# Perceiver stack on 8 cores: another order of work at the opening of the first cross-attention, and 1/std applied behind four projections

## What was changed

At the opening x and the tables are issued from ScalarE's queue, ahead of the table load, and the rest is issued in another order on SyncE. x is normed ahead of the context's statistics; its gain and shift are applied by ScalarE when it reads the turned y. The lo part of the first key weights is made by GpSimd, one hi copy by ScalarE, and the later rounds of the context are interleaved with the first keys on TensorE. The first sine and cosine multiply, and the sign flip of the sine, are done by halves, and two of the first four swap transfers are issued by ScalarE.

At four norms (first attention, FFN, second attention, experts) y is only centred, and 1/std, made on 128 rows by two roots and one reciprocal, is applied where the projections are read. At three norms the turning of y stands ahead of the last three matmuls of the key units before it; fillers are taken out or made fewer. The shift b_o is added to x ahead of time, so that the gained norm of the second cross-attention writes the new x.

```diff
+def norm_roots(a, n):
+
+    a.wait_ge(n.var_ready, n.nth)
+    a.activation(n.std, n.var, ACT.Sqrt, bias=EPS)
+    a.activation(n.twin, n.var, ACT.Sqrt, bias=EPS).then_inc(n.std_ready, 1)
 
 
...
+def norm_centre(v, n, src, dst):
+    v.wait_ge(n.var_ready, n.nth)
+    v.tensor_scalar(dst, src, n.mean, None, ALU.subtract).then_inc(n.normed, 1)
+
+
+def norm_inverse(v, n):
+    v.wait_ge(n.std_ready, n.nth)
+    v.reciprocal(n.rstds, n.stds).then_inc(n.normed, 1)
+
...
+def norm_gained(v, chain, n, src, dst, gain, shift, to=None):
     v.wait_ge(n.var_ready, n.nth)
     v.scalar_tensor_tensor(out=dst, in0=src, scalar=n.mean, in1=gain, op0=ALU.subtract, op1=ALU.mult)
     v.wait_ge(n.std_ready, n.nth)
     chain(v.reciprocal(n.rstd, n.std))
-    v.scalar_tensor_tensor(out=dst, in0=dst, scalar=n.rstd, in1=shift, op0=ALU.mult, op1=ALU.add).then_inc(n.normed, 1)
+    v.scalar_tensor_tensor(out=dst if to is None else to, in0=dst, scalar=n.rstd, in1=shift, op0=ALU.mult,
+                           op1=ALU.add).then_inc(n.normed, 1)
 
 
 def norm_turn(pe, k, n, src, bank):
-    pe.wait_ge(n.normed, n.nth)
+    pe.wait_ge(n.normed, n.nth_normed)
     for d in range(KD):
         last = pe.transpose(bank[:, d * N:(d + 1) * N], src[:, d * P:(d + 1) * P], k.ident[0:N, 0:N])
     last.then_inc(n.turned, 1)
...
+def centred_vector(v, chain, k, n, bank):
 
     norm_stats(v, chain, n, k.x[:, :])
-    norm_plain(v, chain, n, k.x[:, :], k.y[:, :])
+    norm_centre(v, n, k.x[:, :], k.y[:, :])
+    norm_inverse(v, n)
     norm_copy(v, n, bank, k.yT[:, :, :])
 
...
+def cross0_swap(engine, k, j, quads):
+    c = k.c0
+    for quad in quads:
+        to, of = 32 * quad, 32 * (quad ^ 1)
+        engine.dma_start(c.kr[j % 2][to:to + 32, :], c.ks[j % 2][of:of + 32, :]).then_inc(c.swapped[j % 2], 16)
+
+
...
+    def key_weights(part, done):
         cols = slice(part * HALF, part * HALF + HALF)
         sp.dma_start(k.stream.at("wk0", KD)[:, :, cols], i.wk0.rearrange("p (k n) -> p k n", k=KD)[:, :, cols]).then_inc(done, 16)
+
+    key_weights(0, c.early_loaded)
+    sp.dma_start(c.sin, i.sin).then_inc(c.angles_loaded, 16)
+    sp.dma_start(c.cos, i.cos).then_inc(c.angles_loaded, 16)
     k.stream.next += 1
+    k.stream.load(sp)
+    key_weights(1, k.stream.loaded["a"])
+    k.stream.load(sp)
     sp.dma_start(k.rows0[:, :, :], i.rows0).then_inc(k.rows0_loaded, 16)
-    sp.dma_start(c.cos, i.cos).then_inc(c.angles_loaded, 16)
-    sp.dma_start(c.sin, i.sin).then_inc(c.angles_loaded, 16)
-    k.stream.load(sp, 2)
 
     for j in range(PAIRS):
         sp.wait_ge(c.sined, j + 1)
...
-            sp.dma_start(c.kr[j % 2][to:to + 32, :], c.ks[j % 2][of:of + 32, :]).then_inc(c.swapped[j % 2], 16)
+        cross0_swap(sp, k, j, range(2) if j == 0 else range(4))
         if j == 1:
...
+    pool.wait_ge(c.wk_hi, 1)
+    cross0_weights_lo(pool, k, 0)
     pool.wait_ge(c.turned_lo, CTX0_ROUNDS)
     for u in range(1, PAIRS // 2):
...
+    def deviations_inverted(part):
         t = parts[part]
         v.wait_ge(c.std_ready, part + 1)
         chain(v.reciprocal(c.rstd[:, t], c.std[:, t]))
-        for u in range(t.start, t.stop):
+
...
     def parts_of_round(r):
 
-        v.wait_ge(c.gained, r + 1)
-        chain(v.tensor_copy(k.hiT[:, :, round_cols(r)], k.gainedT[r % 2]))
+        if r == 1:
+            v.wait_ge(c.gained, 3)
+        else:
+            v.wait_ge(c.gained, 1 if r == 0 else r + 2)
+            chain(v.tensor_copy(k.hiT[:, :, round_cols(r)], k.gainedT[r % 2]))
         v.tensor_tensor(k.loT[:, :, round_cols(r)], k.gainedT[r % 2], k.hiT[:, :, round_cols(r)].bitcast(F32),
                         ALU.subtract).then_inc(c.turned_lo, 1)
 
+    v.wait_ge(k.x_loaded, 16)
+    norm_stats(v, chain, q.n, k.x[:, :])
+    norm_plain(v, chain, q.n, k.x[:, :], k.y[:, :])
     statistics(0)
-    normed_rows(0)
+    deviations_inverted(0)
+    normed_rows(range(0, 4))
     statistics(1)
     parts_of_round(0)
-    normed_rows(1)
-    v.wait_ge(k.x_loaded, 16)
-    norm_stats(v, chain, q.n, k.x[:, :])
+    deviations_inverted(1)
+    normed_rows(range(4, 6))
     parts_of_round(1)
-    v.wait_ge(c.wk_hi, 1)
-    cross0_weights_lo(v, k, 0)
-    v.wait_ge(k.rows0_loaded, 16)
-    norm_gained(v, chain, q.n, k.x[:, :], k.y[:, :], k.rows0[:, 0, :], k.rows0[:, 1, :])
+    normed_rows(range(6, 8))
     parts_of_round(2)
     parts_of_round(3)
...
     def multiply(j):
-        v.wait_ge(c.keys, j + 1)
+        v.wait_ge(c.keys, j + 2)
         need(v, c.scored, j - AHEAD0 + 1)
-        if j == 0:
-            v.wait_ge(c.angles_loaded, 32)
-            v.wait_ge(c.signed, 1)
         for to, by, done in ((c.ks[j % 2], c.sin, c.sined), (c.kc[j % AHEAD0], c.cos, c.multiplied)):
             if j in (1, 3):
...
+    def multiply_first():
+        for half in range(2):
+            part = slice(half * HALF, half * HALF + HALF)
+            v.wait_ge(c.keys, half + 1)
+            v.wait_ge(c.signed, half + 1)
+            last = v.tensor_tensor(c.ks[0][:, part], keys0_half(k, 0, half), c.sin[:, part], ALU.mult)
+            if half == 1:
+                last.then_inc(c.sined, 1)
+            last = v.tensor_tensor(c.kc[0][:, part], keys0_half(k, 0, half), c.cos[:, part], ALU.mult)
+        last.then_inc(c.multiplied, 1)
+
     def rope(j):
...
+    multiply_first()
     multiply(1)
+    rope(0)
     query_blocks(v, k, q)
-    rope(0)
...
+    a.dma_start(k.x[:, :], k.i.x).then_inc(k.x_loaded, 16)
+    a.dma_start(k.tables[:, :], k.i.tables).then_inc(k.tables_loaded, 16)
...
+    for d in range(KD):
+        last = a.activation(k.yT[:, d, :], k.psD[:, d * N:(d + 1) * N], ACT.Identity, scale=k.table("gl0")[:, d:d + 1],
+                            bias=k.table("bl0")[:, d:d + 1])
+    last.then_inc(q.n.copied, 1)
     gain(0)
+    gain(1)
     deviations(1)
-    gain(1)
-    norm_root(a, q.n, 1.0 + EPS, EPS * EPS)
     weights_hi(0)
+    a.wait_ge(c.gained, 2)
+    a.activation(k.hiT[:, :, round_cols(1)], k.gainedT[1], ACT.Copy).then_inc(c.gained, 1)
     gain(2)
     gain(3)
+
+    a.wait_ge(c.angles_loaded, 32)
+    for half in range(2):
+        for quad in (1, 3):
+            rows, cols = slice(32 * quad, 32 * quad + 32), slice(half * HALF, half * HALF + HALF)
+            last = a.activation(c.sin[rows, cols], c.sin[rows, cols], ACT.Copy, scale=-1.0)
+        last.then_inc(c.signed, 1)
+    a.wait_ge(c.sined, 1)
+    cross0_swap(a, k, 0, range(2, 4))
     weights_hi(1)
-
-    a.wait_ge(c.angles_loaded, 32)
-    for quad in (1, 3):
-        rows = slice(32 * quad, 32 * quad + 32)
-        last = a.activation(c.sin[rows, :], c.sin[rows, :], ACT.Copy, scale=-1.0)
-    last.then_inc(c.signed, 1)
     query_scale(a, k, q)
     for part in range(2):
         tiles = slice(part * KT // 2, (part + 1) * KT // 2)
...
     c, q, w = k.c0, k.q0, k.c0.w
     pe.wait_ge(k.constants, 1)
-    for r in range(CTX0_ROUNDS):
+    norm_turn(pe, k, q.n, k.y, k.psD)
+
+    def context_turn(r):
         for t in range(2):
             pe.wait_ge(c.normed, 2 * r + t + 1)
             for d in range(KD):
                 last = pe.transpose(round_bank(k, r)[:, d, t * P:(t + 1) * P], k.raw[:, 2 * r + t, d * P:(d + 1) * P], k.ident[:, :])
         last.then_inc(c.turned, 1)
-        if r == 1:
-            keep_clock(pe, k, k.psE, 10)
-        if r == CTX0_ROUNDS - 1:
-            keep_clock(pe, k, k.psE, 6)
+
+    keep_clock(pe, k, k.psE, 6)
+    context_turn(0)
+    context_turn(1)
+    keep_clock(pe, k, k.psE, 10)
+    context_turn(2)
+    keep_clock(pe, k, k.psE, 1)
 
     def keys(j, halves=range(2)):
         need(pe, c.multiplied, max(0, j - 1) if j <= AHEAD0 + 1 else j)
         if j == 1:
-            pe.wait_ge(c.gained, 3 + halves.start)
+            pe.wait_ge(c.gained, 4 + halves.start)
         if j % 2 == 0:
             pe.wait_ge(c.wk_lo, j // 2 + 1)
         cols = slice(j * P, (j + 1) * P)
...
                 pe.wait_ge(c.turned_lo, 2 * half + 2)
             part = slice(P + half * HALF, P + half * HALF + HALF)
             for d in range(KD):
+                if j == 0 and half == 0 and d == KD - 1:
+                    context_turn(3)
                 last = three(pe, keys0_half(k, j, half), (c.wkh[:, d, cols], c.wkl[:, d, cols]),
                              (k.hiT[:, d, part], k.loT[:, d, part]), d == 0, d == KD - 1)
-        if halves.stop == 2:
+        if j == 0 or halves.stop == 2:
             last.then_inc(c.keys, 1)
 
...
     keys(0, range(0, 1))
     keys(1, range(0, 1))
-    norm_turn(pe, k, q.n, k.y, k.psD)
     keys(0, range(1, 2))
     keys(1, range(1, 2))
     query_project_tensor(pe, k, q, "wq0")
-    keep_clock(pe, k, k.psB, 3)
+    keys(2, range(0, 1))
     query_turn_tensor(pe, k, q)
-    keys(2)
+    keys(2, range(1, 2))
     pe.wait_ge(q.blocks, q.nth)
     wv = k.stream.at("wv0", KD)
...
 
-def keys1_make(pe, k, count):
+def keys1_make(pe, k, count, amid=None):
 
     c = k.p1
     for u in range(c.made, c.made + count):
...
```

(102 more changed lines are left out.)

26 lines of the change are left out of this document (10 added, 16 removed).

## The program it belongs to

```python
# layer 0
x = x + cross_attention(norm(norm(x)) * g + b, norm(ctx) * g + b)  # 16 heads of 64, rope on keys
x = x + differential_attention(norm(x))                 # 16 heads, causal, group norm, Wc
h = silu(norm(x) @ w1 * s1) * (norm(x) @ w2 * s2)       # ternary weights, 1024 wide
x = x + (gelu(gelu(h @ h1 * s) @ h2 * s) @ w3 * s3)
# layer 1
x = x + norm(cross_attention(norm(x) * g + b, [norm(x), norm(ctx)])) * g_o + b_o
q, kv = norm(x) @ Wq + bq, norm(x) @ Wkv + bkv
x = x + multi_query_attention(q, kv) @ Wo               # 8 heads of 128
x = x + experts(norm(x))      # sigmoid routing of 32 experts, top 8, shared expert; dense here
```

## Baseline

| what | value |
|---|---|
| median of 3 runs | 267.64 us (267.36 to 268.7) |
| the profiled execution's own time | 268.49 us |
| its span, slowest core | 266.7 us (all cores 264.1 to 266.7) |
| TensorE busy | 240.4 us, 90% of the span |
| VectorE busy | 159.8 us, 60% |
| ScalarE busy | 120.3 us, 45% |
| GpSimd busy | 67.2 us, 25% |
| granted TensorE clock | 1.000 on both dies |
| chain that ended last | TensorE 67%, VectorE 18%, issue 6%, ScalarE 6%, DMA 3% |

### Profiler output for the unedited kernel

The page is one execution under the profiler, slowest core; times in us unless marked ns, Lnnn a source line. Parts: engine busy times, 40 slices in busy tenths (PEclk is TensorE's granted clock), DMA queues, the critical chain, the costliest instruction groups (busy, mean ns, idle before and its releaser), DMA issues.

```text
span 266.7 us, 6353 instructions; the slowest of 8 cores (264.1 to 266.7 us)
## 1 busy us (share of the span) xinstructions
PE 240.4 (90%) x2693; PEld 185.1 (69%) x2693; DVE 159.8 (60%) x314; ACT 120.3 (45%) x200; POOL 67.2 (25%) x56
## 2 busy tenths in 40 slices
PE   0399989999998999898999998979989999999994
PEld 0395868988997654665555686968779887765552
DVE  2797899977862229764122558888886054465232
ACT  1164533546696557444041524744747332462210
POOL 1005727848342210000093000617270000000000
PEclk9999999999999999999999999999999999999999
DMA  5995789999615699331707960000099999970000
GB/s 90 263 341 172 177 262 256 235 240 235 201 49 170 193 296 317 140 128 57 294 1 211 279 252 2 2 2 2 4 238 301 330 337 339 347 280 0 2 0 10
DMA packets 9772, 47.05 MB, mean 176 GB/s; under 512 B 1552, under 2 KB 1936, under 8 KB 6800
## 3 DMA queue, kind: packets, MB, share of 16 engines
q1 hardware_dynamic: 9744, 46.65, 57.9%
HBM read 42.39 MB, written 0.07 MB: 159 GB/s over the span
## 4 chain that ended last, share of the span: by engine, by line
PE 67%; DVE 18%; issue 6%; ACT 6%; DMA 3%; SPq 0%; DVEq 0%; ACTq 0%
PE psA L1078 5%; PE psA L114 4%; PE psE L1643 3%; PE psE L92 3%; PE psF L74 3%; ACT workspace L247 3%; DMA raw<-in_ctx 3%; DVE workspace L1183 3%; PE psF L75 2%; PE psF L76 2%; PE psE L83 2%; PE psA L74 2%; PE psB L107 2%; PE psE L114 2%; PE psB L74 2%
## 5 line engine op out<-in xcount | busy, mean ns | idle before, releaser
L260 POOL TENSOR_TENSOR pl<-workspace,ph 128x1152 fp32r<-128x1152 f32 x6 | 16.0, 2674 | 39.4 <-ACT ph L254 39.4
L74 PE MATMUL psF<-ctx_hi,ph 128*128 128x258 f32 x68 | 20.5, 301 | 0.8 <-DVE pl L260 0.8
L75 PE MATMUL psF<-ctx_lo,ph 128*128 128x258 f32 x68 | 19.2, 283 | 0.0
L76 PE MATMUL psF<-ctx_hi,pl 128*128 128x258 f32 x68 | 19.2, 283 | 0.0
L247 ACT ACTIVATE turned<-turned 128x1024 f32<-128x1024 f32 x8 | 8.5, 1060 | 13.4 <-DVE turned L498 13.4
L1183 DVE TENSOR_REDUCE workspace<-workspace 128x128 f32<-128x1152 f32 x6 | 13.3, 2232 | 1.7 <-ACT workspace L1245 1.3
L74 PEld LDWEIGHTS psF<-ctx_hi,ph 128*128 128x128 f32 x68 | 12.8, 189 | 1.5 <-DVE pl L260 1.1
L1014 POOL TENSOR_TENSOR slot_b<-slot_b,workspace 128x2048 f32<-128x2048 f32 x1 | 4.6, 4585 | 36.6 <-DMA slot_b<-in_f_w 36.6
L487 DVE TENSOR_TENSOR workspace<-psA,workspace 128x1024 f32<-128x1024 f32 x10 | 11.9, 1218 | 3.0 <-PE psA L76 3.0
L75 PEld LDWEIGHTS psF<-ctx_lo,ph 128*128 128x128 f32 x68 | 12.9, 190 | 0.0
L76 PEld LDWEIGHTS psF<-ctx_hi,pl 128*128 128x128 f32 x68 | 12.8, 189 | 0.0
(11 more groups left out here) (460 smaller groups left out, 674.3 us busy)
## 6 DMA issues: line engine op xcount, KB each, us to landing
workspace<-workspace SPq DMA_DIRECT2D x32, 128.0 KB, 3.9
turned_e<-in_e SPq DMA_DIRECT2D x3, 768.0 KB, 9.3
probs_e<-in_e SPq DMA_DIRECT2D x3, 768.0 KB, 17.7
rows_e<-in_e SPq DMA_DIRECT2D x3, 768.0 KB, 22.9
slot_b<-in_f_w SPq DMA_DIRECT2D x2, 1024.0 KB, 8.1
probs_h<-in_f_h SPq DMA_DIRECT2D x2, 1024.0 KB, 9.2
rows_h<-in_f_h SPq DMA_DIRECT2D x2, 1024.0 KB, 15.3
weights_e<-in_e SPq DMA_DIRECT2D x2, 768.0 KB, 13.0
```

Source lines behind the costliest of these rows:

```text
L74: pe.matmul(out, lh, rh, start=start, stop=False)
L75: pe.matmul(out, lh, rl, start=False, stop=False)
L76: return pe.matmul(out, ll, rh, start=False, stop=stop)
L260: engine.tensor_tensor(w.pl[e % 2][:, 0:w.tiles, :], pr, w.ph[e % 2][:, 0:w.tiles, :].bitcast(F32), ALU.subtract).then_inc(w.rested, 1)
```

## Timing with the edit

Change in run time: +0.69%.

The changed kernel took 270.31 us (median of 5 runs, 268.83 to 271.47) against 267.7 us before (the medians differ by 1.0%); the ratio of the runs is 1.0069 with a 95% interval of 1.0042 to 1.0097. Timed again beside other kernels on another chip it was 1.0047 (1.0025 to 1.007). It is slower, where 263.3 us was forecast. The profiled execution took 268.83 us, with spans of 263.5 to 267.0 us.

The account below looks back on a forecast made before the run. TensorE is busy 90% of the span, but the opening's chain and VectorE and ScalarE at later norms limit in places. 267.6 - 2.4 (opening) - 2.3 (norms) = 262.9, 0.4 kept back: 263.3 us, between 261.4 and 265.6.

Parts of the forecast that it names:

- the new opening: Stretch up to the first scores, at 30.83 us before: scores were to start about 2.4 us earlier, carried into the steady part.
- The later norms: Layer norms behind the opening: centring alone, a dropped residual add, earlier turning of y and fewer fillers were to save 2.3 us.
- VectorE loses about 2 us before the keys: Opening: about 2 us less VectorE work; first key matmul at about 17.2 us, second context half at 20.4, 1.5 us earlier.
- The weight split given to GpSimd: Opening: the 0.69 us key weight split, which the first key matmul waited for, leaves VectorE; part of the 2 us.
- Starting the sine multiply with the first half of the keys, and sharing the swap transfers between two queues: Opening, first rope: with the sine work by halves, these were to help scores start about 2.4 us earlier.
- The clock: Opening, TensorE: filler matmuls still take 4.11 us from 12.44, so round two can't be turned before 16.5 us.
- The norms' gains: Later norms: 0.43 us at attention, about 0.5 experts, 0.42 residual add, 0.8 first attention, 0.3 second query; FFN perhaps 0.1 lost.
- The other side that the prediction named: Opening: x and tables delay the context by 3 us, TensorE's clock cools before the keys; 268.3 us; slower given 0.03.

## Looking back

### Why the prediction was wrong

The main cause of the 0.7% loss is the new opening. Run alone, with the old norms, it took 269.67 us, 1.0049 times the time before (1.003 to 1.0067), and the cores' spans were 1.32 us longer on the mean. It was forecast to gain 2.4 us. The later norms, run alone, gained 0.89 us on the mean of all cores (ratio 0.9979, 0.9956 to 1.0002), not 2.3.

- **"VectorE loses about 2 us before the keys" failed.** The forecast was that normalising x while the context lands, and moving the split of the key weights and a cast off VectorE, would free it of about 2 us before the first keys. It took the x norm as work that fits while the context lands. It fits only if x is there, and in program order VectorE does nothing else until it is. From ScalarE's queue, issued at 0.75 us, x was there at 5.6 us on the mean of the cores and at 7.85 on the slowest, and four context statistics were done at 8.61 us in place of 6.94. This 1.7 us used up what moving the weight split and a cast away gave: on the mean of the cores the first key matmul stayed where it was (17.27, before 17.11) and its second half came 0.94 us later, not 1.5 earlier. The forecast had started from the marks of the core that was slowest before (18.7 and 21.9 us); there the first key matmul did come early, at 16.98 us, but the second half only at 21.86, and another core became the slowest, with 19.22 and 22.98. The order is not all of the 1.7 us: with the context's statistics put ahead of x again, and x turned later, they were done at 7.88 us, 0.7 earlier, and the rest was still there, with VectorE waiting for the context to land. That kernel's mean over the cores was level with before (265.22 and 265.26 us) and so still short of the norms' gain.
- **The weight split given to GpSimd was put at no cost to VectorE.** On seven of the eight cores it ran beside the normalising of the next two tiles, which then took 1.7 to 1.8 us in place of 0.73, and TensorE was waiting for just these rows; on the eighth it lengthened a subtraction from 0.69 to 1.34 us. No run took this apart from the rest, so what it cost the whole is not shown.
- **Starting the sine multiply with the first half of the keys, and sharing the swap transfers between two queues, gave less than forecast.** The sine product ended 0.36 us later than before, so the halves recovered about 0.6 of the 0.94. The swap then took 5.22 us to the rope sum against 4.42; with all four transfers on one queue it took 5.15, so the second queue gave nothing.
- **An order that the prediction passed over.** The copy of the query blocks moved behind the rope sum, and the first scores wait for both. Moved back, the stretch from the rope sum to the first scores fell from 2.17 to 1.60 us. With it the first scores were 1.60 us later than before (31.04 and 29.44), where 2.4 us earlier was forecast.
- **The clock.** The prediction had the filler matmuls ahead of the third context round at 4.11 us, as before, and so kept TensorE busy. With x ahead of the context six filler calls came earlier and took the slow part on themselves (0.24 us a matmul); the later ones took 2.40 us in all on the slowest core (0.12 a matmul) and ended before there were rows to turn. TensorE idled there for 0.8 to 3.1 us in all, and on two of the eight cores the granted clock then stood at 0.50, 1.2 in place of 2.4 GHz, for 3.4 us; on these the way from the first key matmul to the second context half took 4.9 us, against 3.8 on the others. When the change was timed a second time, 22 of 72 core spans had a mean clock of 0.9965 or less (2 of 168 before); they averaged 266.67 us, the others 265.18. Each of the 14 runs of both timings had at least one such core, and in 10 of them such a core was the slowest, which sets the time. With 18 filler calls for 10 in this gap and five more ahead of the first scores, 3 of 88 were left, and the slowest core came from 267.87 to 267.40 us on average; before it was 266.63. So the clock is not all of the loss. It is a part by the 1.1 us that it cost the two cores above; how large a part of the slowest core's loss is open: the 0.47 us won back is uncertain by 0.8 us, and on the mean of all cores 22 of 72 at 1.5 us each would make 0.46 of the 0.72 us lost, an estimate that puts the whole difference of these cores down to their clock. That the activity of TensorE is what releases a throttled clock is also how the Trainium skill describes it (TensorE: Matmul & The Clock Gate, "What's actually happening"); the trace agrees as far as the falls followed idle stretches (1.06 and 0.95 us on core 0), though cores 1, 5 and 6 idled for 1.6 to 1.75 us and kept their clock.
- **The norms' gains were right, their losses not.** Measured in the profiled executions, mean of the cores: 0.91 us at the first attention (0.8 forecast), 0.25 at the second query (0.3), 0.93 at output and second attention norm (0.85), 0.58 at the experts (0.5), in all 2.7. But the FFN lost 0.50 us, not 0.1: the forecast named what the stage waits for, the copy of the last key unit, and missed how far the y transposes ahead of it push that unit back. The expert stage gave 0.6 us back: its first projection starts earlier, while the routing waits for ScalarE. In core 0 before, the sigmoid followed the gate logits at 236.07; after, it started at 235.70, when its table load, begun only when the reciprocal behind the second root was done, had ended. So 0.86 us at the projection became 0.27 at the first turn of hidden values (241.02, before 241.29). Timeline of core 0 after the change:

```profile
233.93 0.20 ACT L176 ACTIVATE e_norm_rest<-e_norm_mv 64x1 f32<-64x1 f32 x1
...
234.41 1.28 ACT L1669 ACT_TABLE_LOAD   x1 [0.27 <-DVE e_norm_rest L192]
...
235.00 1.93 PE L1696 MATMUL psA<-turned_e,yT 128*64 128x256 f32 x16
...
235.70 0.29 ACT L1669 ACTIVATE e_score<-psF,e_norm_rest 128x32 f32<-128x32 f32 x1
...
241.02 0.59 PE L1705 MATMUL psB<-ident,workspace 128*128 128x128 f32 x2 [0.65 <-DVE workspace L1645]
```

- **The other side that the prediction named** was the one that came: x delays VectorE's statistics and the clock falls before the keys. It was put at 268.3 us and given no chance of its own; a slower kernel had 0.03, far too little for a mechanism that was seen. It had one price wrong as well: it took a delay of 3 us to use up the norms' gain, and 1.7 us was enough, with the other losses above.

Still open: how much of the context's later landing (statistics at 7.88 us even with the context first, 6.94 before) comes from x and the tables on a second queue, how the 0.8 us longer swap arises, how much of the loss is the clock's, and why the parts alone (1.32 later, 0.89 earlier) do not quite add up to the 0.72 us that all cores lost on average when the change was timed again, on another chip; single profiled executions differ by as much.

### What to carry to other kernels

Before work is moved ahead in an in-order engine's program, look up when its input lands, on the slowest core: an early wait holds all that stands behind it; here VectorE stood still for 6.28 us on that core, where it had been 2.87. When the work around filler matmuls moves, count the idle time behind them again, and on many cores judge by the slowest core over several runs, since a clock that falls on three cores in ten is in almost every run. A wait removed at a projection is worth only as much as the next table load, copy or routing chain leaves of it.

### What the runs showed of the hardware

On core 6 two normed tiles on VectorE took 1.82 us beside GpSimd's split of the key weights, which took 1.27. On core 7, where GpSimd came later, they took 0.73, and it was the next subtraction that grew, to 1.34 us from 0.69 (timeline of core 7 after the change, VectorE):

```profile
13.36 0.73 DVE L480 TENSOR_SCALAR raw<-raw,c_mean,c_rstd 128x256 f32<-128x256 f32 x2
15.69 1.34 DVE L490 TENSOR_TENSOR ctxT_lo<-turned,ctxT_hi 128x512 fp32r<-128x512 f32 x1 [1.60 <-ACT ctxT_hi L604]
```

TensorE on that core waited for the same subtraction:

```profile
17.18 0.72 PE L74 MATMUL psA<-ctxT_hi,wk_hi 128*128 128x512 f32 x1 [2.37 <-DVE ctxT_lo L490]
```

So an operation of 0.69 us given from VectorE to GpSimd made VectorE's own work beside it 1.1 us longer on core 6, and 0.65 us longer on core 7. The Trainium skill (SBUF — State Buffer, "SBUF: two separate sides") says that the two engines share a port pair as an exclusive lock for a whole instruction; the trace agrees. A clock that had risen also fell again at full load: on core 0 it stood at half from 17.6 to 20.9 us while TensorE was busy throughout, so the price is paid after the idle time and not in it.
